# Dense attentions: paired waits, whole late units, values projected early; a second layer norm joined to the feed-forward ahead of it

**Profiler page.** The page is one execution under the profiler, slowest core; times in us unless marked ns, Lnnn a source line. Parts: engine busy times, 40 slices in busy tenths (PEclk is TensorE's granted clock), DMA queues, the critical chain, the costliest instruction groups (busy, mean ns, idle before and its releaser), DMA issues. The chain is left out here.

```text
span 1553.8 us, 27460 instructions
## 1 busy us (share of the span) xinstructions
PE 1350.4 (87%) x9166; PEld 1004.6 (65%) x9166; DVE 987.2 (64%) x3022; ACT 884.2 (57%) x2570; POOL 488.4 (31%) x856
## 2 busy tenths in 40 slices
PE   2599999999999895896789999798799898899889
PEld 1488888889889783695444444486455675445467
DVE  4699999999999514435468996323257345777241
ACT  2288888888888601421457778441675423557631
POOL 3244444444444122344330000344012341123343
PEclk9799999999999997997969999998899798789899
DMA  4010010010000002100000000001100100000000
GB/s 172 4 32 16 16 30 15 15 30 15 15 31 2 1 0 86 69 0 7 1 1 2 2 2 2 1 1 40 58 1 2 41 1 7 2 2 3 2 1 28
DMA packets 20355, 29.51 MB, mean 19 GB/s; under 512 B 3984, under 2 KB 17056, under 8 KB 19872
## 3 DMA queue, kind: packets, MB, share of 16 engines
q1 hardware_dynamic: 20256, 28.23, 5.6%
HBM read 26.91 MB, written 1.05 MB: 18 GB/s over the span
## 5 line engine op out<-in xcount | busy, mean ns | idle before, releaser
L2108 ACT ACTIVATE arena<-ps 128x512 f32<-128x512 f32 (+3 forms) x384 | 184.4, 582 | 57.6 <-PE ps L1842 57.3
L1961 DVE TENSOR_REDUCE btlow<-ps 128x1 f32<-128x512 f32 x256 | 159.4, 684 | 43.8 <-PE ps L1833 43.7
L753 ACT ACTIVATE h_probs<-h_probs,h_recip 128x256 f32<-128x256 f32 (+1 forms) x256 | 107.8, 468 | 36.8 <-DVE h_recip L632 33.0
L683 POOL TENSOR_TENSOR xn<-xn,h_cross 128x128 f32<-128x128 f32 x128 | 65.5, 511 | 196.9 <-DVE h_cross L615 196.9
L613 DVE SCALAR_TENSOR_TENSOR xn<-h_qkv,h_rs,arena 128x128 f32<-128x128 f32 x256 | 107.9, 422 | 2.3 <-POOL h_rs L690 2.3
L690 POOL TENSOR_TENSOR h_rs<-h_ms,a_power 128x2 f32<-128x2 f32 x128 | 90.7, 709 | 10.0
L538 PE MATMUL ps<-ident,h_probs 128*128 128x128 f32 x432 | 72.4, 283 | 19.1 <-ACT h_probs L753 18.2
L1833 PE MATMUL ps<-btst 48*128 48x512 f32 x256 | 82.2, 465 | 3.0 <-ACT btst L2071 0.8
L519 PE MATMUL ps<-a_wh,xl 128*128 128x384 f32 x256 | 83.4, 407 | 0.9 <-PEq L285 0.9
L744 ACT ACTIVATE xn<-h_qkv 128x128 f32<-128x128 f32 x256 | 78.7, 324 | 4.6 <-DVE h_qkv L604 4.6
L727 ACT ACTIVATE h_probs<-ps,h_negmax 128x256 f32<-128x256 f32 (+1 forms) x128 | 58.9, 460 | 34.1 <-DVE xn L645 33.4
(11 more groups left out here) (412 smaller groups left out, 3642.3 us busy)
## 6 DMA issues: line engine op xcount, KB each, us to landing
a_w<-in_wqkv SPq DMA_DIRECT2D x16, 384.0 KB, 3.1
a_bias<-in_bqkv SPq DMA_DIRECT2D x16, 192.0 KB, 3.3
a_wo<-in_wo SPq DMA_DIRECT2D x1, 2048.0 KB, 11.8
f_raw<-in_w_gu SPq DMA_DIRECT2D x4, 512.0 KB, 9.9
i_gu<-in_wq_gu SPq DMA_DIRECT2D x1, 1408.0 KB, 6.1
arena<-in_b_win SPq DMA_DIRECT2D x1, 1280.0 KB, 6.5
x<-in_x SPq DMA_DIRECT2D x1, 1024.0 KB, 5.3
a_mask<-in_mask_a SPq DMA_DIRECT2D x1, 1024.0 KB, 8.7
```

Source lines behind the costliest of these rows:

```text
L753: ins = nc.scalar.activation(probs[:, m % 2, c0:c1], probs[:, m % 2, c0:c1], ACT.Copy, scale=recip[:, m % 2, j:j + 1])
L1961: nc.vector.tensor_reduce(tops[:, h, t, c:c + 1], scores, AX.X, ALU.max).then_inc(piece_read, 1)
L2108: nc.scalar.activation(probs[b % PROBS][:, e, c0:BANK], ps[:, bank_of("st", i), c0:BANK], ACT.Exp, scale=float(DH) ** -0.5).then_inc(exp_r ...
```

**Timings so far.**

| what | value |
|---|---|
| time, median of 3 | 1554.23 us |
| the profiled execution: its own time, its span | 1555.36 us, 1553.8 us |
| PE, DVE, ACT, POOL busy, share of the span | 87%, 64%, 57%, 31% |
| mean granted TensorE clock | 0.926 |
| L1961 DVE maxima of 512 scores | x256, mean 684 ns, idle before 43.8 us, 43.7 of it behind PE ps L1833 |
| L2108 ACT exponentials | x384, mean 582 ns, idle before 57.6 us, 57.3 of it behind PE ps L1842 |
| L1833 PE pieces of scores, 512 wide, first attention (btst) | x256, mean 465 ns |

**Computes.**

```python
x = x + _L0_attn_a_ref(_layernorm(x), ...)
x = x + _L0_ffn_ref(_layernorm(x), ...)
x = x + _L0_attn_b_ref(_layernorm(x), ...)   # normalizes once more inside, and adds its own input
...
x = x + _L1_attn_b_ref(_layernorm(x), ...)   # causal
x = x + _L1_ffn_ref(_layernorm(x), ...)

def _L0_attn_b_ref(X, ln_w, ln_b, W_in, W_out):      # 16 heads of 16 channels
    Xn = (X - mu) * jax.lax.rsqrt(var + LN_EPS) * ln_w + ln_b
    Q, K, V = jnp.split(jnp.einsum('bsd,df->bsf', Xn, W_in), 3, axis=-1)
    ...
    Q, K = (_rope(Q), _rope(K))
    probs = jax.nn.softmax(jnp.einsum('bhqd,bhkd->bhqk', Q, K) / jnp.sqrt(Dh), axis=-1)
    ctx = jnp.einsum('bhqk,bhkd->bhqd', probs, V)
    ...
    return jnp.einsum('bsd,df->bsf', ctx, W_out) + X
```

**Change tried.** In the dense attentions: both matmuls of a score pair wait for both banks and then run; all four early projections stand ahead of the first stack, with the values' projections after stacks 0 and 1 and in banks of their own; late units are projected and stacked whole between groups of pieces; VectorE places half of the early stacks in the first attention too, as it did in the second; matmuls on the still unused output bank (`keep_warm`) are added ahead of step 0. The second norm (n3) becomes a `TileNorm` inside the feed-forward ahead of it, one tile behind the first; its input is `xn`, written in place. In every `TileNorm` the addition of epsilon moves from GpSimd to VectorE.

```diff
     def vector_stats(self, dve, t, added):
...
+        dve.wait_ge(self.aggr_ready, t + 1)
+        self.nc.vector.tensor_scalar(self.rs[:, t:t + 1], self.mv[:, t, 1:2], EPS_LN, None, ALU.add).then_inc(self.var_ready, 1)
     def pool_rstd(self, pool, t):
-        pool.wait_ge(self.aggr_ready, t + 1)
-        self.nc.gpsimd.tensor_scalar(rs, self.mv[:, t, 1:2], EPS_LN, 1.0, ALU.add, ALU.mult).then_inc(self.var_ready, 1)
...
 def feed_forward(...)
+        second = second and second(ctx, (NORM, NORM + 1))
...
+                if second and n >= 4:
+                    second.tensor_turn(pe, n - 4)
...
+                if second and 0 <= n - 2 < T:
+                    second.vector_stats(dve, n - 2, norm.norm_ready)
+                if second and 0 <= n - 3 < T:
+                    second.vector_norm(dve, n - 3, norm.also_added)
+                if second and n >= 4:
+                    second.vector_low(dve, n - 4)
...
 def attend(nc, sem, tag, a):
-    PROJECT_AT = {0: (4, 0), 1: (4, 1), 4: (5, 0), 5: (5, 1), 10: (6, 0), 11: (6, 1), 14: (7, 0), 15: (7, 1)}
-    VALUES_AT = {2: (0, 0), 3: (0, 1), 8: (1, 0), 9: (1, 1)}
-    SELECT_AT = {6: (4, 0), 7: (4, 1), 12: (5, 0), 13: (5, 1), 18: (6, 0), 19: (6, 1)}
-    SELECT_IN = {2: (7, 0), 3: (7, 1)}
+    PROJECT_AFTER = {3: 4, 7: 5, 15: 6}
+    STACK_AFTER = {13: 4, 19: 5, 27: 6}
+    STACK_IN = {1: (7, 0), 2: (7, 1)}
+    TURN_AFTER, LAST_PROJECT = 33, 35
...
+            def piece(*both):
+                for e in both:
+                    claim("piece", e)
...
+                for e in both:
+                    one_piece(e)
...
+            def keep_warm(times):
+                for _ in range(times):
+                    nc.tensor.matmul(ps[:, OUT, 0:D], ident[:], xp[0][:, 0, 0:D].bitcast(F32), start=True, stop=True)
...
-            for i in range(SOON + 1):
-                if i < SOON:
-                    project(i, 0)
-                    project(i, 1)
-                if i >= 1:
-                    stack(i - 1, range(PAIRS))
-            for e in range(DUE[0]):
-                piece(e)
+            for i in range(SOON):
+                project(i, 0)
+                project(i, 1)
+            for i in range(SOON):
+                stack(i, range(PAIRS))
+                if i < 2:
+                    values(i, 0)
+                    values(i, 1)
+            for e in range(0, DUE[0], 2):
+                piece(e, e + 1)
+                e += 1
                 if e == TURN_AFTER:
                     maxima(0)
...
+                if e in STACK_AFTER:
+                    stack(STACK_AFTER[e], (0, 1))
+                    stack(STACK_AFTER[e], (2, 3))
+                if e in PROJECT_AFTER:
+                    project(PROJECT_AFTER[e], 0)
+                    project(PROJECT_AFTER[e], 1)
+                if e == LAST_PROJECT:
+                    project(7, 0)
+                    project(7, 1)
+                    claim("out", 0)
+                if e > LAST_PROJECT:
+                    keep_warm(1)
+            keep_warm(4)
...
-                if i >= 1 and causal:
+                if i >= 1:
                     place(i - 1)
...
-                    place(i - 1, (0, 2) if causal else range(PAIRS))
+                    place(i - 1, (0, 2))
+            take_values(0)
+            take_values(1)
...
-                with nc.sbuf_tensor("b_xn", [P, T, D], F32) as xnn:
-                    layer_norm(nc, sem, "n3", xn, xnn, None, ps, ident, split=xp)
+                    second=lambda ctx, banks: TileNorm(nc, sem, ctx, "n3", xn, xn, ps, ident, banks, split=xp))
```

More of the change, by code:

```diff
@@ L176, in __init__ @@
         (self.stats_ready, self.aggr_ready, self.var_ready, self.rstd_ready, self.norm_ready, self.turned, self.evacuated,
-         self.high_ready, self.power_ready) = (
-            sem(tag + n) for n in ("stats", "aggr", "var", "rstd", "norm", "turned", "evac", "high", "power"))
+         self.high_ready, self.power_ready, self.also_added) = (
+            sem(tag + n) for n in ("stats", "aggr", "var", "rstd", "norm", "turned", "evac", "high", "power", "also"))
     def transposes(self, t):
@@ L209, in pool_also @@
             pool.wait_ge(self.norm_ready, t + 1)
-            self.nc.gpsimd.tensor_tensor(self.x[:, t, :], self.x[:, t, :], self.nat[:, t, :], ALU.add)
+            self.nc.gpsimd.tensor_tensor(self.x[:, t, :], self.x[:, t, :], self.nat[:, t, :], ALU.add).then_inc(self.also_added, 1)
     def tensor_turn(self, pe, t):
@@ L886, in _, with feed_forward @@
                 ins.then_inc(high_ready, 1)
-def feed_forward(nc, sem, tag, x, xnT, ps, wgu, wdn, scale_gu, scale_out, tiles, norm=None, loads=(), out=None, weights=None):
+def feed_forward(nc, sem, tag, x, xnT, ps, wgu, wdn, scale_gu, scale_out, tiles, norm=None, loads=(), out=None, weights=None, second=None):
     sem.stage_ends()
@@ L943, in _ @@
                 weights.tensor_bias(pe, ps, NORM)
-            for n in range(T + 3):
+            for n in range(T + 4):
                 t = n
@@ L954, in _ @@
                     last.then_inc(down_done, 1)
-                if norm and n >= 3:
+                if norm and 0 <= n - 3 < T:
                     if weights and n == 3:
@@ L983, in _ @@
                     norm.scalar_evacuate(act, t)
+                if second:
+                    second.scalar_evacuate(act, t)
         @block.vector
@@ L1015, in _ @@
                 norm.pool_start(pool)
+            if second:
+                second.pool_start(pool)
             for i, (n, j) in enumerate(items):
@@ L1030, in _ @@
                     norm.pool_also(pool, n - 2)
+                if second and n >= 2:
+                    second.pool_rstd(pool, n - 2)
     sem.free()
@@ L1524, in attend @@
     PAIRS = 4
-    PROJECT_AT = {0: (4, 0), 1: (4, 1), 4: (5, 0), 5: (5, 1), 10: (6, 0), 11: (6, 1), 14: (7, 0), 15: (7, 1)}
-    VALUES_AT = {2: (0, 0), 3: (0, 1), 8: (1, 0), 9: (1, 1)}
-    SELECT_AT = {6: (4, 0), 7: (4, 1), 12: (5, 0), 13: (5, 1), 18: (6, 0), 19: (6, 1)}
-    SELECT_IN = {2: (7, 0), 3: (7, 1)}
+    PROJECT_AFTER = {3: 4, 7: 5, 15: 6}
+    STACK_AFTER = {13: 4, 19: 5, 27: 6}
+    STACK_IN = {1: (7, 0), 2: (7, 1)}
+    TURN_AFTER, LAST_PROJECT = 33, 35
     def placed_by(i, pair):
-        if causal and i < SOON and pair % 2:
+        if i < SOON and pair % 2:
             return placed_too, i * PAIRS // 2 + pair // 2 + 1
-        return placed, (i * PAIRS // 2 + pair // 2 + 1 if causal and i < SOON else
-                        i * PAIRS + pair + 1 - (SOON * PAIRS // 2 if causal else 0))
+        return placed, i * PAIRS // 2 + pair // 2 + 1 if i < SOON else i * PAIRS + pair + 1 - SOON * PAIRS // 2
     PARTS = [(g, n) for g in range(H // GROUP) for n in ((1, 0) if causal else (0, 1))]
@@ L1629, in project_takes @@
         takes(("unit", i), *range(first, first + (1 if causal else 2)))
-    for i in range(SOON + 1):
-        if i < SOON:
-            project_takes(i)
-        if i >= 1:
-            for pair in range(PAIRS):
-                takes(("select", (i - 1) * PAIRS + pair), pair)
+    for i in range(SOON):
+        project_takes(i)
+    for i in range(SOON):
+        for pair in range(PAIRS):
+            takes(("select", i * PAIRS + pair), pair)
+        if i < 2:
+            takes(("values", i), PROJ + 2 * i, PROJ + 2 * i + 1)
     early = 0
@@ L1643, in attend @@
             early += 1
[L1644 to L1652, removed]
+        if e in STACK_AFTER:
+            for pair in range(PAIRS):
+                takes(("select", STACK_AFTER[e] * PAIRS + pair), 6 + pair % 2)
+        if e in PROJECT_AFTER:
+            project_takes(PROJECT_AFTER[e])
+        if e == LAST_PROJECT:
+            project_takes(7)
     takes(("out", 0), OUT)
@@ L1659, in attend @@
                      ("st", b * GROUP + 2), ("st", b * GROUP + 3), *(("piece", e) for e in other_pieces(b))]
-        if b in SELECT_IN:
-            i, part = SELECT_IN[b]
+        if b in STACK_IN:
+            i, part = STACK_IN[b]
             ring += [("select", i * PAIRS + 2 * part), ("select", i * PAIRS + 2 * part + 1)]
@@ L1763, in _ @@
                     low(i, rotated[:, i % 2])
+            value_bias(0)
+            value_bias(1)
             late_unit(4)
-            value_bias(0)
             late_unit(5)
-            value_bias(1)
             late_unit(6)
@@ L1806, in values @@
                     for e, (xs, ws, k) in enumerate(passes):
-                        mm = nc.tensor.matmul(ps[:, PROJ + part, t % 2 * D:(t % 2 + 1) * D], xs[:, k, t * P:(t + 1) * P],
+                        mm = nc.tensor.matmul(ps[:, bank_of("values", half) + part, t % 2 * D:(t % 2 + 1) * D], xs[:, k, t * P:(t + 1) * P],
                                               ws[:, k, QK:3 * D], start=(e == 0), stop=(e == len(passes) - 1))
@@ L1826, in stack, with one_piece @@
                             mm.then_inc(selected, 1)
-            def piece(e):
-                h, t, c, wide = PIECES[e]
```

(33 more changed lines are left out.)

12 lines of the change are left out of this document (5 added, 7 removed).

**Forecast.** It took the second feed-forward's tail with its norm and both dense attentions' run-ups as what changes, steady steps staying: 1554.2 - 5 - 9 - 3 - 4 - 1 = 1532 us, 8 times in 10 between 1517 and 1546.

**Outcome.** Slower: a run takes 1.6% more time than it did.

The changed kernel takes 1579.70 us (median of 4 runs, 1578.48 to 1582.17) against 1554.86 us before on the same chip: ratio 1.0163, 95% interval 1.0146 to 1.0181. It is 25 us slower where 22 us faster was forecast. One execution among all that were timed here took 2163.78 us at a granted clock of 0.553, where its kernel's others took 1551 to 1561, and is left out of the medians. The profiled execution took 1580.88 us, its span is 1579.2 us, 25.4 us more than the 1553.8 us of before.

What follows compares the result with a forecast made beforehand.

Steps and rivals of the forecast that it cites:

- the norm: Tail of the second feed-forward: 17.1 us to the first projection becomes a 9 us chain, less 3 us of transposes; net 5 us.
- the first attention ahead of its steps: First attention, pieces ahead of step 0: 46.6 us become 38 us, 9 us saved, with pieces starting about when they do now.
- its steps: First attention, steps at half speed from 798 to 820: warming matmuls shrink 22 us to 17.6; 3 of 4.4 us counted.
- the second attention: Second attention's run-up of 37.8 us: values leave, the early chain grows by 2 us, better clock; 4 us net saved.
- the smaller norm chains: Norm chains elsewhere in the kernel get smaller, saving 1 us.
- the values move into gaps of the chain: Both attentions, early section: values fit gaps while first units are made; first pieces start about as now, second attention's chain grows 2 us.
- without the values the stretches from first piece to step 0 shrink: Both attentions, first piece to step 0: 46.6 us to 38 in the first; 37.8 us in the second, 4 us net saved.
- a pair waiting for both banks changes little: Score pairs in both attentions: ScalarE frees the second matmul's bank, so both end as now; steady steps stay.
- warming matmuls save 3 us of the half-clock steps: First attention, wait ahead of the steps: warming bridges it, so 22 us at half speed would be 17.6; 3 us counted.
- the joined norm brings 5 us net: Second norm: statistics, power, scaling and turn run beside the next tile's down projection; only the last chain stays, 5 us net.
- the losing side: Both attentions: projections before stacks delay first pieces 6 us, whole units drain banks, second norm slows the tail; 1560 us, slower 0.04.

**Why the prediction was wrong.**

Forecast was 1532 us; the kernel took 1579.70. The main cause is the new order ahead of the first pieces, with the values' projections in it: that section of the change alone, put into the kernel before, made it 1578.11 us against 1555.05. By terms, with the forecast first: the norm -5, measured -5.0; the first attention ahead of its steps -9, measured +10.2; its steps -3, measured +1.3; the second attention -4, measured +21.3; the smaller norm chains -1, measured -2.4.

**That the values move into gaps of the chain, so that the first pieces start when they do now.** This step failed, and it decided the sign. The distance from first projection to first piece grew from 25.3 to 31.5 us in the first attention and from 15.7 to 28.7 in the second, where 0 and 2 were forecast. The granted clock hardly differs there (0.84 and 0.81 before, 0.91 and 0.78 after), so it is no matter of the clock. TensorE takes its matmuls in the order of its one queue: a stack (the matmul that brings a projected unit into the operand of the scores) behind the values' projections waits with them although its operands are there. And the values were given the PSUM banks of units 2 and 3, which come free only when those units are split, which needs the stacks ahead. The trace of the second attention shows TensorE waiting 2.84 and 2.77 us for those banks, and stacks 2.5 to 8 us apart where they had been some 3 us apart. The second stack starts at 1305.17 us, as soon as the values that began at 1300.63 are through, though all that it needs was done at 1299.26. The Trainium skill says of the queue (PSUM — Partial Sum Buffer, "Engine vs sequencer instructions") that matmuls start and complete in program order. The trace agrees. With the values behind the last stack the changed kernel took 1566.79 us, with projections and stacks interleaved as before besides 1562.57. In that last kernel the early stretches are still 4.3 and 4.9 us longer than before. In the second attention all of it lies between the last stack and the first piece, 6.5 us instead of 1.6, where the values' matmuls run for 5.9 us. The gaps were not free room, and in these orders work placed ahead of the pieces was paid almost in full.

**That without the values the stretches from first piece to step 0 shrink, 46.6 us to 38 and the second attention's 37.8 too.** This failed. With the early section alone in the kernel before, values taken out and late units still in halves, they were 45.0 and 37.3 us. The clock in them fell from 0.87 and 0.82 to 0.75 and 0.64, so no run shows what the values cost there at an equal clock. With the whole change they were 50.6 and 41.9 us. In the kernel with the values last and the projections interleaved, going back from whole late units to halves took the first attention's stretch from 48.5 to 44.8 us at the same clock. The projection of a whole unit keeps TensorE for 3.1 us at full clock and for 5.2 where it runs mostly at half, while the four banks of pieces feed VectorE for 2.5 us. The changed kernel's first attention shows it (L1804 projection, L1850 piece, L1994 VectorE's maxima):

```profile
770.96 1.22 PE L1804 MATMUL ps<-xh,b_wl 128*128 128x512 f32 x2
...
776.05 0.73 PE L1850 MATMUL ps<-btst 48*128 48x512 f32 x4
776.59 2.48 DVE L1994 TENSOR_REDUCE btlow<-ps 128x1 f32<-128x512 f32 x4 [4.24 <-PE ps L1850]
```

In the second attention the same edit changed the stretch from 39.8 to 39.6 us only. The warming matmuls stood in the way there, as is told below; with their share taken off, whole units would leave 38.4 us and halves 36.4, by an estimate. And the stretch moves with the clock by itself: with the norms alone changed it was 41.0 us instead of 37.8, at a clock of 0.72 instead of 0.82. So the price of whole units is less sure there.

**That a pair waiting for both banks changes little, as both matmuls would end when they end now, and the steady steps stay.** This failed too, by a small term repeated in every step. Forty steps of the first attention at full clock take 117.4 us in the changed kernel and 114.3 both before and with single waits put back. The first matmul of the pair used to run while the second one's bank was still being read; now this time is idle, the second comes 0.1 us later, and so does what follows it. With single waits put back alone the changed kernel took 1568.95 us, 10.8 less. By the estimate from stretches with like clocks 5 to 6 us of them are the waits; the rest went with more clock at the start of the steps. So this is the second cause, well behind the first.

**That warming matmuls save 3 us of the half-clock steps.** No run shows that they do. The granted clock in the first 25 us of steps went from 0.55 to 0.80 in the first attention and from 0.79 to 0.64 in the second. With the early section alone in the kernel before, which has no warming at all, it was 0.84 and 0.57. The price does show. The changed kernel has these lines ahead of step 0 of the first attention:

```profile
798.70 4.88 DVE L1994 TENSOR_REDUCE btlow<-ps 128x1 f32<-128x512 f32 x8 [2.89 <-PE ps L1850]
...
801.78 2.42 PE L1881 MATMUL ps<-xh,ident 128*128 128x256 f32 x10
```

Step 0 needs VectorE's last maxima, which end at 803.58; before the change it followed them by 0.15 us, here it starts at 804.13, so the warming held it up for 0.4 us, and in the second attention (1357.46 to 1358.96) for 1.4, by this estimate. With half of the warming and late units in halves it was 1.9 and 3.2 us, as the warming ran at half clock. As for what the clock goes by: in the stretches to step 0, which have longer waits in the changed kernel, it fell from 0.87 to 0.73 and from 0.82 to 0.67. The Trainium skill (TensorE: Matmul & The Clock Gate, "What's actually happening") has the throttled state as the default, released by activity. The traces agree in part, in these stretches; in the early stretch of the first attention, with waits of 2.9 us in it, the clock rose from 0.84 to 0.91, and the same code of the second attention was granted 0.82 in one kernel and 0.72 in another.

**That the joined norm brings 5 us net.** The size was right. The first projection comes at 722.04 us instead of 727.00; the norms' part alone gives 1550.99 us against 1555.23, ratio 0.9980 (0.9969 to 0.9990). From the last scaling of a feed-forward tile to the first projection it is 10.0 us instead of 17.1, close to the estimated 9 for the last chain. One reading behind it was off: in those 17.1 us TensorE mostly waits (4.85 us busy), but VectorE was busy for 12.3.

The forecast named the losing side and gave it 1560 us, with delays of 6 us for both first pieces; they were 6.2 and 13.0. It had the four projections ahead of the first stack as the reason, and not the values between the stacks nor their own time; and the second norm, which it made part of the loss, gained. Its weight, 4 in 100, was the worst number of all: the chain of the early section had been read as time with gaps, and no gap had been checked against the waits of the values themselves.

The prices do not add up to the total. The early section alone costs 23 us and the norms alone gain 4.2, which leaves 6 us for paired waits, whole units and warming, while undoing the paired waits gave 10.8. Each edit also moves the clock that the steps start with. With single stretches compared, the order holds: the early section first, by far. Put back to interleaved projections and halves, with the values still ahead of the pieces, the paired waits and part of the warming kept, the kernel took 1555.43 us, as before the change, though it has the norm's gain.

**What to carry to other kernels.**

Before moving work into a gap of an in-order engine, write down what each moved instruction waits for and which instruction behind it the critical chain needs; a gap is usable only if the moved work is ready when it opens and done when it closes. Work between instructions that wait anyway can be cheaper than the same work ahead of all of them: taking the values out from between the pieces gave back 1.6 and 0.5 us, at a lower clock, and ahead of the pieces they cost 4.3 and 4.9 us in the best order tried. A wait for two resources ahead of two instructions turns work on the first into idle time; it lowers the engine's busy time (102.6 us instead of 112.6 in forty steps), which looks like a gain and is not: the steps took 3.1 us longer. Filler work on a path must end before what it fills for is ready, or it is a delay itself.

**What the runs showed of the hardware.**

The same steps took quite different times, and this went with the clock that was granted at their start. In the second attention, with the same code of the steps and paired waits, they took 126.5 us where the first 25 us were granted 0.86, and 132.8 us where they were granted 0.64. That is 6.3 us, as much as several of the effects looked for, so single stretches and not totals were compared. The spread of a kernel's runs may have the same source: the kernel with interleaved projections ran between 1558.14 us, at a mean granted clock of 0.930, and 1565.30 us, at 0.925, the one with single waits between 1568.54 and 1569.03.

Two matmuls on different halves of the rows do overlap: a pair of pieces 512 wide runs in 0.50 us from first start to last end when issued together, and in 0.93 us when the second starts 0.43 us after the first.
